# Four recurrent layers in another order of issue on every engine, GpSimd work in smaller pieces, and sums of squares by column tiles

### What does this kernel compute?

```python
def _mamba2_layer(h, Wi, cw, cb, dtb, Alog, Dh, gw, Wo):   # h is the layer's input after an RMS norm
    z, xBC, dt = jnp.split(h @ Wi, [256, 256 + 512], axis=-1)
    xp = jnp.pad(xBC, ((0, 0), (3, 0), (0, 0)))
    xBC = jax.nn.silu(cb + sum(xp[:, k:k + L, :] * cw[:, k] for k in range(4)))   # four taps in time
    xs, Bm, Cm = jnp.split(xBC, [256, 256 + 128], axis=-1)                        # xs: 8 heads of 32
    dt = jax.nn.softplus(dt + dtb)
    # scan over 256 tokens: hs = hs * exp(dt * A) + (dt * xs) B ;  y = hs C
    y = ys + Dh * xs
    y = y * jax.nn.silu(z)
    y = y * rsqrt(mean(y * y, axis=-1) + eps) * gw
    return y @ Wo                                            # added to the residual h
```

### What does the change do?

Four things. The order of issue of a turn is new on all five engines (the turns of the PSUM tables follow it): decay, y, projections, M, E and the taps are placed otherwise, the gate is issued in the turn after on VectorE and GpSimd, and there goes ahead of GpSimd's taps. GpSimd's sums of the taps, its sum and its product of the gate are issued in pieces of at most 256 columns, twice to four times as many instructions over the same elements. The sums of squares are formed with the ones as weights and the squares as moving data, each chunk in a column tile of 32 of its own, which leaves them as rows. A new copy on ScalarE and one small matmul then turn them into the [128, 4] layout that VectorE reads.

```diff
@@ -177,6 +177,7 @@
     eb = [sb(f"eb{i}", [P, 4, CHUNK]) for i in range(EBUFS)]
     yts = [sb(f"yt{p}", [P, 2, UNIT]) for p in range(2)]
     gsq = wmods[:, 0:2 * UNIT].rearrange("p (q t) -> p q t", q=2)
+    ssr = wmods[:, 2 * UNIT:2 * UNIT + P]
     ms2 = sb("ms2", [P, UC])
     rs2 = sb("rs2", [P, UC])
 
@@ -222,12 +223,12 @@
             table[kind, m] = len(table) + (2 if table is TURN_A else 0)
 
     for n in range(FIRST, STEPS + 1):
-        for kind, m in (("hT", n + 2), ("x2", n + 1), ("z0", n + 1), ("z1", n + 1), ("xt0", n + 1),
-                        ("xt1", n + 1), ("x3", n + 2), ("bt", n + 1), ("x0", n + 2), ("x1", n + 2)):
+        for kind, m in (("x0", n + 1), ("x1", n + 1), ("hT", n + 2), ("x2", n + 1), ("z0", n + 1),
+                        ("z1", n + 1), ("xt0", n + 1), ("xt1", n + 1), ("x3", n + 2), ("bt", n + 1)):
             claim(TURN_A, kind, m)
         for kind, m in (("S", n), ("E", n), ("inter", n), ("out", n - 1), ("G", n + 1)):
             claim(TURN_G, kind, m)
-        for kind, m in (("dt", n + 2), ("ssq", n - 1), ("cum", n + 2), ("cT", n + 2)):
+        for kind, m in (("cT", n + 1), ("dt", n + 2), ("ssq", n - 1), ("sst", n - 1), ("cum", n + 2)):
             claim(TURN_M, kind, m)
 
     def turn_a(kind, m):
@@ -448,7 +449,8 @@
             acc = cv[3][:].rearrange("p (b t) -> p b t", b=2)
             for s in (1, 2, 3):
                 t = prod[s - 1][:].rearrange("p (b t) -> p b t", b=2)
-                ins = nc.gpsimd.tensor_tensor(acc[:, :, s:], acc[:, :, s:], t[:, :, :SEQ - s], ALU.add)
+                for b in range(2):
+                    ins = nc.gpsimd.tensor_tensor(acc[:, b, s:], acc[:, b, s:], t[:, b, :SEQ - s], ALU.add)
                 if s < 3:
                     ch.link(ins)
                 else:
@@ -461,12 +463,18 @@
             yt = yts[n % 2]
             g.wait_ge(s_yt, n + 1)
             odd = yt[:].rearrange("p q (b i t) -> p q b i t", b=2, i=2)[:, :, :, 1, :]
-            nc.gpsimd.tensor_tensor(odd, odd, yi[:].rearrange("p b q t -> p q b t"), ALU.add).then_inc(s_yo, 1)
+            for q in range(2):
+                ins = nc.gpsimd.tensor_tensor(odd[:, q], odd[:, q], yi[:, :, q, :], ALU.add)
+            ins.then_inc(s_yo, 1)
             g.wait_ge(s_yo, n + 1)
             for kind in ("z0", "z1"):
                 _, _, free, t = turn_a(kind, n)
                 g.wait_ge(free, t + 1)
-            nc.gpsimd.tensor_tensor(yt[:], yt[:], sz[n % 2][:], ALU.mult).then_inc(s_g, 1)
+            for q in range(2):
+                for b in range(2):
+                    own = slice(b * SEQ, (b + 1) * SEQ)
+                    ins = nc.gpsimd.tensor_tensor(yt[:, q, own], yt[:, q, own], sz[n % 2][:, q, own], ALU.mult)
+            ins.then_inc(s_g, 1)
 
         def root2(n):
 
@@ -499,13 +507,13 @@
         start_rstd(0, slice(0, UC))
         start_rstd(1, slice(UC, CHUNKS))
         for n in range(FIRST, STEPS + 1):
+            causal(n)
+            gate(n - 1)
+            taps(n + 1)
             root2(n - 1)
             root(n + 3)
             decayed(n + 1)
-            causal(n + 1)
-            taps(n + 2)
             finish(n - 1)
-            gate(n)
             if n == -3:
                 masks()
             if n == -1:
@@ -752,50 +760,58 @@
                 return
             pe.wait_ge(s_gsq, n + 1)
             need(pe, pm_r, TURN_M["ssq", n])
-            for c in range(UC):
-                cs = slice(c * P, (c + 1) * P)
-                for q in range(2):
-                    ins = pe.matmul(PM[:, c:c + 1], gsq[:, q, cs], ones[:, 0:1],
+            for q in range(2):
+                for c in range(UC):
+                    ins = pe.matmul(PM[32 * c:32 * c + 32, 0:P], ones[:, 0:32], gsq[:, q, c * P:(c + 1) * P],
                                     start=(q == 0), stop=(q == 1))
             ins.then_inc(pm_w, 1)
 
+        def sumturn(n):
+
+            if not there(n):
+                return
+            pe.wait_ge(pm_r, TURN_M["ssq", n] + 1)
+            need(pe, pm_r, TURN_M["sst", n])
+            pe.matmul(PM[:, 0:UC], ssr, ident[:, 0:P:32], start=True, stop=True).then_inc(pm_w, 1)
+
         pe.wait_ge(s_par, 1)
         for n in range(FIRST, STEPS + 1):
-            decay(8 * n + 4)
-            decay(8 * n + 5)
+            xproj(n + 1, 0)
+            cTr(n + 1)
             S(n)
+            decay(8 * n + 1)
+            decay(8 * n + 2)
+            xproj(n + 1, 1)
+            decay(8 * n + 3)
             hT(n + 2)
             y(8 * n + 0)
             Einter(n)
             dt(n + 2)
+            xproj(n + 1, 2)
+            decay(8 * n + 4)
+            inter(n)
+            y(8 * n + 1)
+            decay(8 * n + 5)
+            y(8 * n + 2)
+            sumsq(n - 1)
             decay(8 * n + 6)
-            xproj(n + 1, 2)
+            sumturn(n - 1)
             zproj(n + 1, 0)
-            y(8 * n + 1)
-            y(8 * n + 2)
-            inter(n)
+            outp(n - 1)
+            zproj(n + 1, 1)
+            y(8 * n + 3)
+            xturn(n + 1, 0)
             decay(8 * n + 7)
-            y(8 * n + 3)
-            sumsq(n - 1)
-            zproj(n + 1, 1)
-            outp(n - 1)
-            xturn(n + 1, 0)
+            y(8 * n + 4)
+            xturn(n + 1, 1)
             cum(n + 2)
-            decay(8 * n + 8)
-            xturn(n + 1, 1)
-            y(8 * n + 4)
+            xproj(n + 2, 3)
             y(8 * n + 5)
-            decay(8 * n + 9)
-            xproj(n + 2, 3)
-            bturn(n + 1)
-            G(n + 1)
-            cTr(n + 2)
-            decay(8 * n + 10)
             y(8 * n + 6)
             y(8 * n + 7)
-            decay(8 * n + 11)
-            xproj(n + 2, 0)
-            xproj(n + 2, 1)
+            bturn(n + 1)
+            decay(8 * n + 8)
+            G(n + 1)
             if n == -2:
                 for k in range(2):
                     late_broadcast(k)
@@ -985,34 +1001,43 @@
             need(act, pm_r, TURN_M["ssq", n - 1] + 1 if n >= 1 else 0)
             nc.scalar.activation(gsq, yts[n % 2][:], ACT.Square).then_inc(s_gsq, 1)
 
+        def sums_copy(n):
+
+            if not there(n):
+                return
+            act.wait_ge(pm_w, TURN_M["ssq", n] + 1)
+            need(act, pm_w, TURN_M["sst", n - 1] + 1 if n >= 1 else 0)
+            nc.scalar.activation(ssr, PM[:, 0:P], ACT.Identity).then_inc(pm_r, 1)
+
         for n in range(FIRST, STEPS + 1):
+            Gs_copy(n)
+            tap(n + 1, 0)
+            E(8 * n + 1)
+            Scopy(n)
             tap(n + 1, 1)
-            Scopy(n)
+            E(8 * n + 2)
+            E(8 * n + 3)
             hnT_copy(n + 2)
+            Eint(n)
+            tap(n + 1, 2)
+            square(n - 1)
             E(8 * n + 4)
+            E(8 * n + 5)
             expv(n + 2)
-            tap(n + 1, 2)
-            Eint(n)
-            E(8 * n + 5)
-            square(n - 1)
+            sums_copy(n - 1)
             E(8 * n + 6)
+            zsilu(n + 1, 0)
             silu(n + 1, 3)
-            zsilu(n + 1, 0)
             silu(n + 1, 0)
-            zsilu(n + 1, 1)
             silu(n + 1, 1)
             silu(n + 1, 2)
+            zsilu(n + 1, 1)
             E(8 * n + 7)
             squares(n + 3)
             split_a(n + 2)
-            E(8 * n + 8)
-            E(8 * n + 9)
             tap(n + 2, 3)
             Btok_copy(n + 1)
-            Gs_copy(n + 1)
-            tap(n + 2, 0)
-            E(8 * n + 10)
-            E(8 * n + 11)
+            E(8 * n + 8)
             if n == -2:
                 for k in range(2):
                     late_out(k)
@@ -1218,7 +1243,7 @@
 
             if not there(n):
                 return
-            v.wait_ge(pm_w, TURN_M["ssq", n] + 1)
+            v.wait_ge(pm_w, TURN_M["sst", n] + 1)
             V.tensor_scalar(ms2[:], PM[:, 0:UC], 1.0 / DI, EPS, ALU.mult, ALU.add).then_inc(s_ms2, 1)
             v.wait_ge(s_ms2, n + 1)
             v.sem_inc(pm_r, 1)
@@ -1287,31 +1312,31 @@
             gates()
 
         for n in range(FIRST, STEPS + 1):
+            normal(n + 2)
+            gate(n - 1)
             cT_copy(n + 1)
             taps(n + 1, 0)
             M(8 * n + 0)
             taps(n + 1, 1)
             M(8 * n + 1)
             dt_bias_add(n + 2)
+            start_next(n + 3)
             M(8 * n + 2)
+            taps(n + 1, 2)
+            yinter(n)
+            finish_b(n - 2)
             M(8 * n + 3)
-            taps(n + 1, 2)
-            finish_b(n - 2)
-            yinter(n)
+            meansq(n - 1)
             M(8 * n + 4)
+            M(8 * n + 5)
             softplus(n + 2)
-            start_next(n + 3)
-            meansq(n - 1)
-            M(8 * n + 5)
             residual(n - 1)
             dtx_(n + 1, 0)
             M(8 * n + 6)
+            M(8 * n + 7)
             dtx_(n + 1, 1)
+            finish_a(n - 1)
             split_b(n + 2)
-            M(8 * n + 7)
-            normal(n + 3)
```

(2 more changed lines are left out.)

### Where does the old version spend its time?

One profiled execution on the slowest core, in us unless ns is written; L12 is line 12 of the kernel. 1 busy time (PEld: TensorE's weight loads), 2 busy tenths in 40 slices (PEclk: granted clock), 3 DMA queues, 4 the chain that ended last, 5 costly groups with the idle time before them and its releaser, 6 DMA issues. The chain is left out here.

```text
span 887.2 us, 15545 instructions
## 1 busy us (share of the span) xinstructions
PE 717.6 (81%) x5399; PEld 459.9 (52%) x5445; DVE 626.5 (71%) x1504; ACT 477.3 (54%) x937; POOL 297.0 (33%) x295
## 2 busy tenths in 40 slices
PE   3279778888888888888773679998889898888887
PEld 3146455555555565555553455655445555545545
DVE  1766999999999989999886446564456666735455
ACT  2158688777777788877540322222356565542321
POOL 2427674444555544444433710022403030004000
PEclk8569899999999999999786989999699999996999
DMA  5301020000010000000000053300000000000322
GB/s 134 144 2 27 8 47 17 6 2 3 17 29 9 2 2 2 3 2 3 2 1 1 23 171 98 95 1 0 1 1 2 1 1 3 1 1 2 97 60 86
DMA packets 33335, 24.54 MB, mean 28 GB/s; under 512 B 17469, under 2 KB 25178, under 8 KB 33258
## 3 DMA queue, kind: packets, MB, share of 16 engines
q1 hardware_dynamic: 30746, 22.75, 9.0%
q10 hardware_dynamic: 2512, 0.79, 0.4%
HBM read 19.73 MB, written 1.31 MB: 24 GB/s over the span
## 5 line engine op out<-in xcount | busy, mean ns | idle before, releaser
L593 PE MATMUL bank<-hnT,wi_all 128*128 128x512 f32 x192 | 108.9, 680 | 19.0 <-DVE cv L1161 7.5
L2103 DVE TENSOR_REDUCE mx<-bank 128x2 f32<-128x512 f32 x128 | 83.7, 686 | 56.8 <-PE bank L1963 56.8
L1161 DVE SCALAR_TENSOR_TENSOR cv<-bank,par,cv 128x510 f32<-128x510 f32 x144 | 107.2, 744 | 22.6 <-ACT cv L892 19.2
L1191 DVE SCALAR_TENSOR_TENSOR eb<-eb,Gs 128x512 f32<-128x512 f32 x128 | 117.8, 933 | 2.9 <-DVE ms L1222 0.7
L2056 ACT ACTIVATE Pt<-bank 128x512 f32<-128x512 f32 x128 | 69.5, 595 | 52.5 <-PE bank L1977 52.5
L1963 PE MATMUL bank<-km,q 32*128 32x256 f32 x512 | 77.6, 419 | 21.0 <-ACT Pt L2056 14.0
L1571 ACT ACTIVATE f_sg<-bank 128x512 f32<-128x512 f32 x56 | 33.5, 598 | 98.3 <-PE bank L1499 94.9
L977 ACT ACTIVATE eb<-bank 128x512 f32<-128x512 f32 x128 | 72.8, 596 | 15.2 <-PE bank L731 14.7
L1657 DVE TENSOR_TENSOR f_it<-f_sg,bank 128x512 f32<-128x512 f32 x56 | 38.4, 685 | 58.3 <-PE bank L1499 46.8
L1508 PEld LDWEIGHTS bank<-moe_down,f_it 128*128 128x128 f32 x448 | 58.6, 197 | 36.2 <-DVE f_it L1663 20.8
L1977 PE MATMUL bank<-qm,km 32*128 32x256 f32 x512 | 73.8, 404 | 0.9 <-ACT Pt L2056 0.9
(11 more groups left out here) (235 smaller groups left out, 1517.1 us busy)
## 6 DMA issues: line engine op xcount, KB each, us to landing
f_cb<-f_rows SPq DMA_DIRECT2D x64, 128.0 KB, 3.0
f_cb<-f_rows SPq DMA_DIRECT2D x64, 64.0 KB, 2.0
cdiag<-negsel SPq DMA_DIRECT2D x8, 256.0 KB, 2.6
cdiag<-cTs SPq DMA_DIRECT2D x128, 3.0 KB
wi_all<-in_W_in SPq DMA_DIRECT2D x1, 1164.0 KB, 10.3
x_tok<-in_x SPq DMA_DIRECT2D x4, 256.0 KB, 15.1
out_x<-x_tok SPq DMA_DIRECT2D x4, 256.0 KB, 2.4
wo_all<-in_W_out SPq DMA_DIRECT2D x1, 512.0 KB, 8.4
```

Source lines behind the costliest of these rows:

```text
L593: pe.matmul(bk[:], wi_all[:, layer(m), off:off + P], hnT[m % 2][:], start=True, stop=True).then_inc(w, 1)
L1161: ins = V.scalar_tensor_tensor(acc[:, :, s:], src[:, :, :SEQ - s], par[:, layer(m), j:j + 1], acc[:, :, s:], ALU.mult, ALU.add)
L1191: V.scalar_tensor_tensor(e[:], e[:], 1.0, Gs[n % 2][:, i // 2, None, :].to_broadcast([P, 4, CHUNK]), ALU.min, ALU.mult).then_inc(s_M, 1)
L2103: V.tensor_reduce(mx[s][:, :, col], PN[H % NB][:].rearrange("p (c t) -> p c t", c=2), AX.X, ALU.max).then_inc(n_r[H % NB], 1)
```

### How long did it take before?

| | |
|---|---|
| median of 3 runs | 887.39 us (886.55 to 889.39) |
| the profiled execution | 888.93 us, span 887.2 us |
| TensorE, whole span | 717.6 us busy (81%) |
| VectorE | 626.5 us (71%) |
| ScalarE | 477.3 us (54%) |
| GpSimd | 297.0 us (33%) |
| VectorE's L1191 (M) from 149.7 to 297.3 us | 49 starts, that is six steps of 8: 147.6 / 6 = 24.6 us a step; 679 ns shortest, 684 median, 1979 longest |
| granted TensorE clock, 110 to 410 us | 0.98 to 1.00 |

### What was predicted before the run?

The prediction took VectorE to bound the recurrent step, with TensorE close behind. From 887.4 us it took 18 for shorter waits and 3 for the sums of squares, and added 1 for losses: 867 us, range 846 to 892.

### Faster or slower?

Change in run time: -1.4%.

The changed kernel takes 875.38 us (874.3 to 878.47) where the kernel before, timed beside it, takes 888.19: a ratio of 0.9856, interval 0.9826 to 0.9887, or 12.8 us less. The profiled execution has a span of 876.7 us.

What follows compares the result with a forecast made beforehand.

Steps and rivals of the forecast that it cites:

- VectorE bounds the step, with part of its busy time waiting for GpSimd's running instruction: Recurrent layers: VectorE busy 45.58 of 50 us, its instructions on two SBUF operands seeming to stand still until GpSimd's ends.
- Half of the 37 us of such waiting goes, 18 us: VectorE in the recurrent layers: 32 us of waits in M plus 5 in hn's scalings; half expected to go.
- A wait was to last 0.6 us at most: VectorE behind GpSimd: with pieces of 256 columns a wait lasts at most 0.6 us instead of 2.35.
- the estimated 0.6 us: GpSimd's product of 1024 columns: each 256-column piece was put at a quarter of 2.35 us.
- 5 us of waiting: VectorE's 64 scalings of hn: averaging 454 ns, they were estimated to take 5 us too much in all.
- The sums of squares save TensorE 1 us a step and 3 us on the path.: TensorE's 16 matmuls a step, 28.9 us in all, run side by side in four column tiles; 3 us off the time.
- 1 us is lost at the start and the end of the pipeline.: Longer path to the mean square (copy, turn) and the pipeline's start and end: 1 us lost together.
- The other side: VectorE waits for the causal G: Start of a turn, G copied and masked just before the first M: 0.8 us a step net loss, 900 us; slower 0.17.

### Why was the prediction right on the direction and short on the size?

The forecast was 867 us with a range of 846 to 892, and the kernel takes 875.4: faster, 12.8 us where 20 were expected (887.4 - 867).

**The main cause of the gain** is that VectorE waits less for GpSimd, by smaller pieces and by where the new order puts them, neither of which gains time alone. VectorE's product M (128x512, eight a step) fell from a mean of 933 to 796 ns, 1.1 us a step. With GpSimd's instructions whole again the new order took 894.0 us, slower than before the change (ratio 1.0049); with the pieces alone in the old order the time stayed (1.0003). Some of both is TensorE's clock, which was at half in more stretches there. With the clock kept full by a wider dt product, the old kernel's step is 24.50 us (M 933 ns; 932 with that edit), the new order with whole instructions 23.86 (M 861) and with pieces 22.96 (M 795).

The cheaper sums of squares, also in the change, are no part of the shorter step that was measured: with the old sums put back ten steps average 23.85 us, and with the new ones 23.9. At full clock they would be: the step goes from 24.5 us to 24.2 with the pieces, to 23.8 with the new order besides, and to 22.96 with the new sums (and the wider dt) besides. The new order by itself, with neither pieces nor new sums, was not run.

**The main cause of the missing part** is TensorE's clock. In the changed kernel it was granted at half once in every step, 0.93 over the layers where it had been 0.98. The half stretch came each time after TensorE had done transposes, small matmuls and the short ones for dt (8 columns), with waits of 0.41 and 0.37 us between them; a third, of 0.48 us, was under way when the clock fell. With that dt product made 128 columns wide, which costs 0.1 us a step, the clock stayed full, the step fell from 23.9 to 22.96 us and the kernel took 867.0 us. The same edit took only 3.4 us from the kernel before. The short dt matmuls are not enough to bring the half clock: the kernel before has them at a clock of 0.98 to 1.00, and the new kernel with the old sums at 1.00 (160 to 260 us). What brings it stays open. The Trainium skill ("TensorE: Matmul & The Clock Gate", section "HAM oscillation — how this bites in real kernels") tells of a clock that falls again in every round of a loop in which TensorE waits long for a transfer. The recurring fall agrees with the trace; the long wait doesn't, as none in the steady steps was over 0.6 us.

Point by point:

- *VectorE bounds the step, with part of its busy time waiting for GpSimd's running instruction.* Right in kind: an M that started 0.92 us into a 2.35 us product of GpSimd took 1.97 us instead of 0.68. The Trainium skill ("SBUF — State Buffer", section "SBUF: two separate sides") has the two engines share a pair of ports that one instruction holds to its end; the trace agrees, M ending 0.54 us after the product. VectorE's taps of the convolution, which read PSUM, took 744 ns before and after, whatever GpSimd did.
- *Half of the 37 us of such waiting goes, 18 us.* As busy time this came out: 128 x (0.933 - 0.796) = 17.5 us of M, 19.4 us of all of VectorE. The half was not worked out from anything, so that it came out is luck. A wait was to last 0.6 us at most, and that held: from 110 to 410 us the longest M is 1.17 us, 0.49 over the undisturbed one. The pieces of the product are dearer than the estimated 0.6 us, 0.85 us on average. None of the 17.5 us was VectorE's scaling of the normalized input, hn (454 to 466 ns): the forecast gave it 5 us of waiting with no undisturbed time beside it, where the shortest in the kernel before takes 273 ns, so 64 x 0.18 = 12 us by that measure, and none of it went. The failing step is that this would all arrive in the time. The forecast took VectorE for the bound and had no term for TensorE's clock, and a step of 23.9 us is what was left, 0.7 less than before and not 1.25 (20 us over 16 steps).
- *The sums of squares save TensorE 1 us a step and 3 us on the path.* The first is right: 1.95 us of matmuls became 0.62 + 0.36. The second was mis-sized, in a way that depends on the clock. With the old sums in the new order and the clock full the step is 23.8 us, against 22.96 with the new ones and a full clock: 0.8 us a step, an estimated 13 us over 16 steps. So it is by chance that the kernel with the wider dt comes to the 867 of the forecast: its sums are worth more than the 3 us they were given. In the changed kernel, where the clock is half once a step, they shorten no step (23.9). Its whole time with the old sums is 880.3 us, and the intervals overlap (0.9842 to 0.9936 against 0.9826 to 0.9887).
- *1 us is lost at the start and the end of the pipeline.* The loss came elsewhere. VectorE's copy into cTs comes once a step. The fourth starts at 128.7 us before and at 128.6 after, so the start wins nothing; the twelve steps to the last copy win 8.2 us (423.9 to 415.6), and the pipeline's end another 7.7. The last gate of the recurrent layers then starts 16.0 us earlier (469.7 to 453.7), but the span is 10.5 us shorter, so 5.5 us go behind it, in code that the change doesn't touch. The attention begins 13.3 us earlier (620.0 to 606.7); from its last score matmul to the end it is 95.5 us before and 98.4 after. In the 26 us from about the mixture's first down product the clock was 0.87 before and 0.80 after, and there TensorE does less:

```profile
504.00:530.00 26.00, 19.00 (x89) 12.37 (x88) 8.29 (x25) 7.27 (x13) 9.49 (x16) 0.87 0.48 147
```

```profile
489.00:515.00 26.00, 17.51 (x86) 11.98 (x85) 6.62 (x19) 6.09 (x11) 8.25 (x16) 0.80 0.46 144
```

  The first row is of the kernel before, the second of the changed one, each 34.3 to 35.3 us after the last gate. That the clock is the whole of the 5.5 us is argued, and was not tried.
- *The other side: VectorE waits for the causal G, the masked product of C and B, at the start of a step.* It waits 4.5 us for it in all the layers, 0.3 a step. The danger that was real wasn't named: TensorE's clock. At 0.93 it took the changed kernel's missing part, and at 0.90 it helped to make the new order with whole instructions 0.5% slower.

### What carries over to other kernels?

When an engine's busy time holds waits inside its instructions, count them against the shortest instance of the same form, and treat the cut in pieces and the order as one change, since the pieces alone delayed the other engine's result (its product went from 2.4 to 4.3 us). After a loop has been shortened, look at the granted clock by stretches: a half stretch at the same place in every step can be what holds the step, and here one short product made wider, at 0.1 us, bought back 0.9 us a step. An experiment on one part of such a loop is to be read at equal clock, or its gain is hidden by the clock's loss.

### What did the runs show of the hardware?

- TensorE's clock fell to half in a stretch of matmuls with waits of at most 0.6 us and with TensorE busy for 91% of the layers' time (45.30 of 50 us). More work for TensorE did not go with a lower clock: in the same order with the dearer old sums of squares the clock from 160 to 260 us was full.
- With the clock half once in every step, ten steps in a row are 23.9 us long each, the half stretches 23.9 us apart; with the wider dt ten steps are 22.96 us each with no half stretch.
- A GpSimd product of 1024 columns that takes 2.41 us whole takes 4 x 1.07 = 4.3 us in four pieces beside the old order of VectorE, and 4 x 0.85 = 3.4 us beside the new one; the shortest piece in the new one takes 0.72 us, where a quarter of the whole is 0.6.
